# Convolutional attention: the bias leaves the exponential's argument and becomes a factor of the values

**Trace summary.** One profiled execution on the slowest core, in us unless ns is written; L12 is line 12 of the kernel. 1 busy time (PEld: TensorE's weight loads), 2 busy tenths in 40 slices (PEclk: granted clock), 3 DMA queues, 4 the chain that ended last, 5 costly groups with the idle time before them and its releaser, 6 DMA issues. The chain is left out here.

```text
span 4540.8 us, 75406 instructions
## 1 busy us (share of the span) xinstructions
PE 4129.6 (91%) x21656; PEld 2784.9 (61%) x21656; DVE 3512.2 (77%) x4640; ACT 2973.2 (65%) x4723; POOL 1259.5 (28%) x1442
## 2 busy tenths in 40 slices
PE   7999999689999999999999999999999999999787
PEld 6787877456666666666666666666666666665332
DVE  2102021789999999999999999999999999998699
ACT  2001010677777777777777777777777777777697
POOL 5544543022222222222222222222222222221453
PEclk9999999799999999999999999999999999999899
DMA  4222221778777777777777777777777777776897
GB/s 137 72 82 84 69 79 51 175 173 182 178 173 184 181 174 188 179 174 184 181 178 186 178 174 188 179 174 191 178 173 188 179 175 189 176 174 149 294 348 257
DMA packets 1359296, 774.94 MB, mean 171 GB/s; under 512 B 1124752, under 2 KB 1173904, under 8 KB 1359248
## 3 DMA queue, kind: packets, MB, share of 16 engines
q1 hardware_dynamic: 1306960, 749.18, 66.4%
q10 hardware_dynamic: 52288, 25.18, 2.3%
HBM read 346.30 MB, written 92.28 MB: 97 GB/s over the span
## 5 line engine op out<-in xcount | busy, mean ns | idle before, releaser
L741 ACT ACTIVATE probs<-s_ps,shift 128x1024 f32<-128x1024 f32 x1024 | 1143.3, 1116 | 415.6 <-DVE shift L838 409.7
L834 DVE TENSOR_REDUCE neg_max<-s_ps 128x1 f32<-128x1024 f32 x1024 | 1250.4, 1221 | 207.3 <-PE s_ps L611 183.9
L626 PE MATMUL t_ps<-ident,probs 128*128 128x128 f32 x4096 | 565.8, 282 | 212.5 <-ACT probs L741 206.0
L908 POOL TENSOR_TENSOR inv_wide<-inv,ones 128x128 f32<-128x128 f32 x512 | 194.6, 401 | 1987.5 <-DVE inv L856 1087.3
L626 PEld LDWEIGHTS t_ps<-ident,probs 128*128 128x128 f32 x4096 | 443.9, 142 | 430.1 <-ACT probs L741 430.1
L611 PE MATMUL s_ps<-k_sb,q_x 128*128 128x512 f32 x2048 | 697.3, 422 | 5.1 <-DMA q_y<-q_x 4.5
L726 ACT ACTIVATE pt_hi<-t_ps 128x512 f16<-128x512 f32 x1024 | 556.6, 594 | 191.5 <-PE t_ps L626 176.0
L811 DVE SCALAR_TENSOR_TENSOR half_lo<-probs,half_hi 128x1024 f16<-128x1024 f32 x512 | 635.0, 1240 | 37.6 <-ACT half_hi L720 33.7
L819 DVE SCALAR_TENSOR_TENSOR pt_lo<-t_ps,pt_hi 128x512 f16<-128x512 f32 x1024 | 651.7, 678 | 6.7 <-ACT pt_hi L726 2.3
L611 PE MATMUL s_ps<-k_sb,q_y 128*128 128x512 f32 x2048 | 646.5, 397 | 0.0
L720 ACT ACTIVATE half_hi<-probs 128x1024 f16<-128x1024 f32 x512 | 542.7, 1060 | 150.9 <-DMA pt_hi<-half_hi 120.7
(11 more groups left out here) (96 smaller groups left out, 6391.9 us busy)
## 6 DMA issues: line engine op xcount, KB each, us to landing
k_sb<-k_scr SPq DMA_DIRECT2D x256, 512.0 KB, 4.5
v_sb<-v_scr SPq DMA_DIRECT2D x128, 512.0 KB, 5.8
x_in<-x SPq DMA_DIRECT2D x63, 1024.0 KB, 7.9
x_in<-x SPq DMA_DIRECT2D x128, 256.0 KB, 3.6
q_x<-q_y SPq DMA_DIRECT2D x256, 128.0 KB, 2.4
q_y<-q_x SPq DMA_DIRECT2D x256, 128.0 KB, 2.5
p_scr<-proj SPq DMA_DIRECT2D x128, 256.0 KB, 2.3
p_in<-p_scr SPq DMA_DIRECT2D x32, 1024.0 KB, 7.3
```

The lines of the kernel that those rows point to most:

```text
L626: mm = nc.tensor.transpose(t_ps[half][:, i * P:(i + 1) * P], probs[:, k % 2, m * P:(m + 1) * P], ident[:, :])
L741: nc.scalar.activation(probs[:, k % 2, :], s_ps[k % 2][:, :], ACT.Exp, bias=shift[:, k % 2:k % 2 + 1], accum_out=sums[:, p % 2, k % NT, k ...
L834: nc.vector.tensor_reduce(neg_max[:, b], s_ps[k % 2][:, :], AX.X, ALU.max, negate=True).then_inc(max_done, 1)
L908: last = nc.gpsimd.tensor_tensor(inv_wide[:, i], inv[:, 2 * half + i, :].unsqueeze(2).to_broadcast([P, 2, DK]), ones.rearrange("p (h d) -> ...
```

**Starting point.**

| what | us |
|---|---|
| median of the timed runs | 4544.83 |
| the profiled execution's own time | 4542.57 |
| span of the profile | 4540.8 |
| TensorE busy in the span | 4129.6 (91%) |
| VectorE busy | 3512.2 (77%) |
| ScalarE busy | 2973.2 (65%) |
| the shift, L838, 1024 instructions | 279.7 |
| mean DMA busy share, 2000 to 2800 us | 0.77 |

**Task.**

```python
scale = DK ** (-0.5)
attn = jnp.einsum('bhnd,bhmd->bhnm', Qh, Kh) * scale + bias   # bias: one number per head
attn = jax.nn.softmax(attn, axis=-1)
out = jnp.einsum('bhnm,bhmd->bhnd', attn, Vh)
p = _conv(out, Wproj, 1)
...
```

**Change tried.** The exponential reads the negated maximum as its bias and waits for it directly. The instruction that made the shift is gone. In the first stage the bias is loaded, b - b is computed for each head at the partitions of its channels, ScalarE takes its exponential, and the result is multiplied into `v_fac`. The load of the bias moves from the attention stage to the first.

```diff
...
         ident = whole.enter_context(nc.sbuf_tensor("ident", [P, P], F32))
         stats = whole.enter_context(nc.sbuf_tensor("stats", [P, CT, B * NCH, 6], F32))
-        keys_and_values(nc, x_chunks, wk, wv, ident, k_scr, v_scr, f_scr, B, C, CT, MT, CH, W)
-        attention(nc, x_chunks, wq, wp, bias, ident, stats, k_scr, v_scr, f_scr, p_scr,
+        keys_and_values(nc, x_chunks, wk, wv, bias, ident, k_scr, v_scr, f_scr, B, C, CT, MT, CH, W)
+        attention(nc, x_chunks, wq, wp, ident, stats, k_scr, v_scr, f_scr, p_scr,
                   B, C, CT, NR, MT, CH, NCH, DK)
...
 
 
-def keys_and_values(nc, x_chunks, wk, wv, ident, k_scr, v_scr, f_scr, B, C, CT, MT, CH, W):
+def keys_and_values(nc, x_chunks, wk, wv, bias, ident, k_scr, v_scr, f_scr, B, C, CT, MT, CH, W):
 
...
         v_inv = sb("v_inv", [P, CT])
         v_fac = sb("v_fac", [P, CT])
+        b_all = sb("b_all", [P, NH])
+        b_off = sb("b_off", [P, CT])
+        b_fac = sb("b_fac", [P, CT])
         ones = sb("ones1", [P, P])
...
         v_stored = [sem(f"v_stored{i}") for i in range(VB)]
         f_stored = sem("f_stored")
+        bias_landed = sem("bias_landed")
+        b_off_done = sem("b_off_done")
+        b_fac_done = sem("b_fac_done")
 
...
                 for ct in range(CT):
                     sp.dma_start(x_in[:, ct, :], x_chunks[0, 0, :, ct]).then_inc(x0_landed[ct], 16)
+
+                sp.dma_start(b_all[:, :], bias.to_broadcast([P, NH])).then_inc(bias_landed, 16)
 
...
                     act.wait_ge(w_landed[i % MT], 16 * (i // MT + 1))
                     nc.scalar.copy(w_hi[:, i, :], v_all[:, i % MT, :]).then_inc(w_hi_done, 1)
+                act.wait_ge(b_off_done, 2)
+                nc.scalar.activation(b_fac[:, :], b_off[:, :], ACT.Exp).then_inc(b_fac_done, 1)
                 with act.Fori(0, B) as b:
...
                                             ALU.subtract).then_inc(w_lo_done, 1)
 
+                dve.wait_ge(bias_landed, 16)
+                for hh in range(2):
+                    own = slice(hh * DK, (hh + 1) * DK)
+                    heads = b_all[own, :].rearrange("p (ct hh) -> p hh ct", hh=2)[:, hh]
+                    nc.vector.tensor_tensor(b_off[own, :], heads, heads, ALU.subtract).then_inc(b_off_done, 1)
+                dve.wait_ge(b_fac_done, 1)
+
                 def split_k(t):
...
                     nc.vector.reciprocal(v_inv[:, :], v_div[:, :]).then_inc(vmax_steps, 1)
                     dve.wait_ge(f_stored, 16 * b + 16)
-                    nc.vector.tensor_scalar(v_fac[:, :], v_div[:, :], 1.0 / P_SCALE, None,
-                                            ALU.mult).then_inc(vmax_steps, 1)
+                    nc.vector.scalar_tensor_tensor(out=v_fac[:, :], in0=v_div[:, :], scalar=1.0 / P_SCALE,
+                                                   in1=b_fac[:, :], op0=ALU.mult, op1=ALU.mult
+                                                   ).then_inc(vmax_steps, 1)
                     dve.wait_ge(vmax_steps, 4 * b + 4)
...
 
 
-def attention(nc, x_chunks, wq, wp, bias, ident, stats, k_scr, v_scr, f_scr, p_scr,
+def attention(nc, x_chunks, wq, wp, ident, stats, k_scr, v_scr, f_scr, p_scr,
               B, C, CT, NR, MT, CH, NCH, DK):
...
         half_lo = sb("half_lo", [P, NR], F16)
         neg_max = sb("neg_max", [P, 2])
-        shift = sb("shift", [P, 2])
         ones = sb("ones2", [P, P])
-        bias_sb = sb("bias_sb", [P, NH])
         sums = sb("sums", [P, 2, NT, 2])
...
         w_hi_done = sem("w2_hi_done")
         w_lo_done = sem("w2_lo_done")
-        bias_landed = sem("bias_landed")
         x0_landed = sem("x2_first_landed")
...
         scores_ready = sem("scores_ready")
         max_done = sem("max_done")
-        shift_done = sem("shift_done")
         ones_made = sem("ones_made")
...
                     if i == CT - 1:
                         k_load(sp, 0, 0)
-                        sp.dma_start(bias_sb[:, :], bias.to_broadcast([P, NH])).then_inc(bias_landed, 16)
                 q_double(sp, 0, 0)
...
                     if k == 0:
                         wait(act, inv_done, pair - 1)
-                    act.wait_ge(shift_done, unit + 1)
+                    act.wait_ge(max_done, unit + 1)
                     if k % 2:
...
                         wait(act, turned, unit)
                     nc.scalar.activation(probs[:, k % 2, :], s_ps[k % 2][:, :], ACT.Exp,
-                                         bias=shift[:, k % 2:k % 2 + 1],
+                                         bias=neg_max[:, k % 2:k % 2 + 1],
                                          accum_out=sums[:, p % 2, k % NT, k // NT:k // NT + 1]
...
                             unit = PU * pair + k
                             if there(unit, UNITS):
-                                h, b = 2 * p + k // NT, slice(k % 2, k % 2 + 1)
+                                b = slice(k % 2, k % 2 + 1)
                                 dve.wait_ge(scores_ready, unit + 1)
...
                                 nc.vector.tensor_reduce(neg_max[:, b], s_ps[k % 2][:, :], AX.X, ALU.max,
                                                         negate=True).then_inc(max_done, 1)
-
-                                dve.wait_ge(max_done, unit + 1)
-                                nc.vector.tensor_scalar(shift[:, b], neg_max[:, b], bias_sb[:, h:h + 1],
-                                                        bias_sb[:, h:h + 1], ALU.subtract, ALU.add
-                                                        ).then_inc(shift_done, 1)
                             if k < 2 and there(pair - 2, PAIRS):
...
                                             (wq_hi, wp_hi)[i // CT][:, i % CT, :], ALU.subtract
                                             ).then_inc(w_lo_done, 1)
-                dve.wait_ge(bias_landed, 16)
                 for c in range(2):
```

**Outcome.** The edit saved 1.4% of the run time.

The changed kernel took 4480.26 us (median of 4 runs, 4476.79 to 4491.34) beside 4543.53 us for the kernel before in the same runs: ratio 0.986, 95% interval 0.9847 to 0.9873, some 63 us less. The profiled execution took 4491.34 us, span 4489.5.

A forecast was written before the change was run, and what follows sets the result against it. TensorE and VectorE were taken to share the limit in the attention stage; 40 us saved in 800, times 1024/245, gives 167 us, less 2 for the first stage: 4,380 us, range 4,310 to 4,460.

The forecast's parts named there:

- not 165: Whole kernel: the forecast gain, 167 us in the attention stage less 2 us for the first stage, giving 4,380 us.
- the removed instruction shortens the way from maximum to exponential by 0.28 us: Attention stage, each unit: 0.33 us from maximum's end to exponential's start would become about 0.05.
- VectorE's queue gets as much shorter per unit: Attention stage: VectorE's queue loses 0.28 us per unit, its load falling from 733.9 to some 667 of 800 us.
- TensorE's waits before the transposes are waits for the shift: Attention stage: 122 waits before transposes shorten by 0.28 us each, 34 us in 800; earlier maxima could make it 69.
- The 40 us in 800: Attention stage: gain taken between 34 and TensorE's 52.3 not-busy us; times 1024/245 it makes 167 us.
- If half of the 34 us turns into other waits, 4,475: Attention stage: half the saving at the 122 transpose waits is lost elsewhere; about 70 us gain remain, kernel 4,475 us.
- The 2 us for the first stage: First stage: a few small instructions and one small load added, an estimated 2 us.
- The rival, a lower granted clock: TensorE, packed more densely, gets clock 0.93; 747.7 us become 804, kernel about 4,600 us; chance of slower 0.03.
- 219 us as TensorE's bound: Attention stage: most to gain if TensorE's 52.3 not-busy us in 800 vanish, kernel 4,328 us; modelled, slightly more possible.

**Why the change gave 63 us and not 165.**

(Units, maxima and exponentials of a pair of heads are numbered 0 to 7; step 4 goes from the start of maximum 4 to the start of maximum 5; times per pair are means over pairs 8 to 118 of the traces.)

The main cause: each pair of heads has a point at which the attention stage waits for a DMA and not for VectorE or TensorE. ScalarE can't overwrite `half_hi` before the first transposing DMA of the pair has landed, and that DMA is issued behind 1.5 MB of loads of keys and values on the same queue. It landed 8.55 us after the issue of the first of these loads in the kernel before and 8.63 in the changed one (8.69 where the maximum was taken over half of the scores, 8.75 with an unread shift put back), though the engines' work in between took less or more time. Exponential 3 of a pair ended 0.64 us earlier, but the landing came only 0.20 us earlier, so much of what VectorE and ScalarE saved in the first four units was spent in front of it: ScalarE's wait grew from 0.94 to 1.38 us per pair, TensorE's idle time in the step behind it from 0.69 to 0.97. With the loads of the values and of x issued behind that DMA, in both kernels, the same change brought 156 us (4485.36 to 4328.92, ratio 0.965); with the loads where they were, 63 (ratio 0.986). Per pair it then brought 1.23 us instead of 0.475, and 0.62 of the 0.76 us between these lie ahead of exponential 4.

What the chain to the landing does pass through is one VectorE instruction, the `half_lo` of the last unit of the pair before, which stands behind the pair's first maximum and its shift. So for the landing one shift of a pair's eight counts: `half_lo` ended 0.28 us earlier, the keys' load was issued 0.28 earlier, exponential 4 started 0.33 earlier. The rest of the pair, from exponential 4 on, became 0.14 us shorter (11.71 to 11.57). Together 0.47 us, over the 111 pairs measured 52.7 of the 53.5 us between the two traces. With the shift put back behind every maximum but read by nobody, the exponentials didn't wait for it, `half_lo` ended 0.34 us later again, and the time went back to that of the kernel before (4559.88 beside 4554.87 us). So the exponential's shorter wait alone brought nothing, and the gain hangs on VectorE's lighter queue. That of the eight shifts the one ahead of this `half_lo` carries most of it fits the times, but no run moved that one alone. With the maximum taken over half of the scores VectorE had another 123 us less work in 800, and the kernel took 4486.74 us beside 4554.87, ratio 0.985, the same as with the change alone.

The prediction, point by point:

- That the removed instruction shortens the way from maximum to exponential by 0.28 us held: the exponential of unit 0 started 0.34 us after the maximum's end before and 0.03 after. That VectorE's queue gets as much shorter per unit held in part. VectorE was busy 687.8 of 800 us where 667 were forecast. Three more units were done in that time, by an estimate from 667 / 245 some 8 us, and `half_lo`, at 1299 ns instead of 1240 in this stretch, took another 7; the other 5 or so are not accounted for.
- That TensorE's waits before the transposes are waits for the shift was the step that failed. The forecast took 97.4 us of waits in 122 places as of one kind, let each shorten by at least 0.28 us, and took 40 of the 52.3 us in which TensorE was not busy. Of TensorE's 1.73 us of idle time per pair before the change, 0.69 lay in step 4, and 0.36 of that went away when the loads of the values and of x were moved behind the DMA. The list of groups of the kernel before, from 2000 to 2800 us, names ScalarE's wait for this DMA, 27.5 us:

```profile
L811 DVE SCALAR_TENSOR_TENSOR half_lo<-probs,half_hi 128x1024 f16<-128x1024 f32 x122 | 151.3, 1240 | 8.3 <-ACT half_hi L720 8.3
L626 PE MATMUL t_ps<-ident,probs 128*128 128x128 f32 x976 | 133.3, 280 | 45.7 <-ACT probs L741 44.1
...
L720 ACT ACTIVATE half_hi<-probs 128x1024 f16<-128x1024 f32 x123 | 130.3, 1060 | 35.4 <-DMA pt_hi<-half_hi 27.5 <-ACT probs L741 1.4
```

I passed over it because it was the smaller one. The runs showed in its place: TensorE's wait before the transposes of unit 4 follows ScalarE's wait for the DMA. It didn't shrink but grew by 0.28 us per pair, and ScalarE's wait grew from 27.5 to 43.6 us in 800. The list also has the matmuls of these transposes idle for 44.1 us only, where their weight loads wait 97.4: more than half of the waits that the sum used ran beside matmuls that still kept TensorE busy. The 40 us in 800 are 1.31 us per pair; measured were 0.475 with the DMA in the way and 1.23 (25.81 to 24.58) without that wait, so the size was about right for a kernel that doesn't wait for the DMA.
- "If half of the 34 us turns into other waits, 4,475" is nearly the measured 4,480, but the prediction held this for the unlucky end and let its range end at 4,460, below it. That the number is near is luck: the DMA that took the rest was not named.
- The 2 us for the first stage were too much: the first exponential started 0.3 us earlier.
- The rival, a lower granted clock, played a small part. In the attention stage (from 820 us to the end of the last exponential) TensorE was at 0.5 of its clock, 1.2 and not 2.4 GHz, for 44.4 us before the change (9 stretches) and for 71.7 us after (17). Between 1000 and 4000 us these are 4 and 10 stretches, and each follows an idle time of 1.7 to 2.4 us before transposes. If TensorE set the pace all through them, the added 27.3 us at half rate cost at most 14 of the 102 us that were missing; with the loads of the values and of x moved, two such stretches were left in the changed kernel, 13.7 us.

The Trainium skill, in "DMA: Bandwidth & Descriptors", section "Queues, rings and completion order", says that SyncE's DMAs use one ring on each of the 16 DMA engines and that each DMA engine consumes what is in its ring in order. The trace fits this: the transposing DMA behind keys and values landed 5.9 us after its issue (7.28 to 13.21), the third of the pair 3.1 (20.04 to 23.16). The Trainium skill, in "Perfetto Trace Analysis", section "Identifying the Most-Contended Engine", warns that TensorE's busy share is not a good measure of how near it is to its limit. Here it misled a little: the prediction had named 219 us as TensorE's bound, all of its time that was not busy. With the change and the moved loads together the kernel took 223 us less (4551.66 to 4328.92), though TensorE was busy only 785.4 of 800 us; its busy time per pair had itself shrunk from 24.52 to 24.13 us.

**What to carry to other kernels.**

Before summing what a shorter instruction is worth in all its repeats, lay one period of the loop out in time and find the waits in it whose end doesn't depend on the engines: a DMA landing behind bulk loads is such a fixed post, and only what lies on the way to its issue, or behind its landing, counts. Average waits per group hide it, since the stalled engine is charged to the exponential and the exponential's own engine to a DMA in another row. A small DMA that an engine waits for is best issued ahead of bulk loads that nobody needs for another half period; here that order alone (the loads of the values and of x behind the first transposing pair of DMAs) was worth 66 us before the change, and 159 after it, which is the distance of the ratios 0.951 and 0.986 times 4551.66. It matters what stands behind the new place: with all the loads, the keys' too, behind the second transposing pair, the doubling of the next queries landed late and the changed kernel took 4898.72 us.

**What was not expected of the hardware.**

- With less work in VectorE's queue other instructions took longer: between 1000 and 4000 us `half_lo` took 1292 ns on average instead of 1242, since 62 of 466 (26 of 458 before) took over 1300 ns, up to 2.3 us, and `x_lo` on GpSimd 1696 instead of 1542 ns. In the changed kernel with the loads of the values and of x moved they took 1233 and 1493 ns. No run isolated the cause.
- Two DMA issues are not equal: SyncE spent 3.13 us issuing a transposing DMA while the loads were draining, and 1.25 us in the same place with the values' load moved behind it (on average over the pairs 3.28 and 1.34).
- In the kernel with all loads late, TensorE was at half of its clock for 382 of the 3,000 us from 1000 to 4000, and it stood 3.4 us per pair; its projection matmuls at the start of a pair, behind that stall, took 471 to 496 ns where they had taken 394 to 413.
